# Product order in a spiking-neuron kernel on one core: four products of one weight, then four of the other

### Which function is being tuned?

```python
xn  = (x - mean) / sqrt(var + eps)          # statistics over each group of two of the 8 batches
inp = einsum('tbnd,de->tbne', xn, W_lif) + b_lif
for t in range(32):                          # scan
    mem = mem + (inp[t] - mem) / 2
    sp  = mem - 1 > 0
    mem = mem * (1 - sp)
out = x + einsum('tbnd,dp->tbnp', xn * (1 - sp), W_rec) + b_rec
# x: (32, 8, 256, 512) float32
```

### What does the change do?

The first four steps keep the old order. From the fifth step on TensorE does the four `W_lif` blocks and then the four `W_rec` blocks, where they alternated. VectorE does the four spikes, and then, per part, a piece of work for the next slab followed by an output. The work itself, its amount, the buffers and the waits stay as they were.

```diff
 # VectorE
+            def next_slab(b, q, part):
+
+                if part == 0:
+                    transpose_chunks(b, q + 1, 0)
+                elif part == 1:
+                    lo_part(b, q + 1, 0)
+                    transpose_chunks(b, q + 1, 2)
+                elif part == 2:
+                    lo_part(b, q + 1, 2)
...
             def step(b, q):
+                if has(b, q, 0):
+                    for part in range(4):
+                        spike(b, q, part)
                 for part in range(4):
-                    if has(b, q, 0):
-                        spike(b, q, part)
-                    if has(b, q, 1) and part == (0 if is_early(b, q + 1) else 1):
-                        transpose_chunks(b, q + 1, 0)
-                        if is_early(b, q + 1):
-                            transpose_chunks(b, q + 1, 2)
+                    if has(b, q, 1):
+                        next_slab(b, q, part)
                     if has(b, q, -1):
                         output(b, q - 1, part)
-                    if has(b, q, 1) and part == 1:
-                        lo_part(b, q + 1, 0)
-                        if not is_early(b, q + 1):
-                            transpose_chunks(b, q + 1, 2)
-                    if has(b, q, 1) and part == 2:
-                        lo_part(b, q + 1, 2)
                     if part == variances_after(b, q):
                         add_eps(b, q - q % 2 + 2)
...
 # TensorE
             def step(b, q):
+                if has(b, q, 0):
+                    for part in range(4):
+                        lif_product(b, q, part)
                 for part in range(4):
-                    if has(b, q, 0):
-                        lif_product(b, q, part)
                     if has(b, q, -1):
                         rec_product(b, q - 1, part)
                     if starts_pair(b, q) and part == 1:
```

More of the change, by code:

```diff
@@ L454, in add_eps, with first_step @@
                                         ALU.add).then_inc(var_eps_ready, n)
+            def next_slab(b, q, part):
[6 more added lines that the diff above has]
+                    lo_part(b, q + 1, 2)
+            def first_step(q):
+                for part in range(4):
+                    spike(0, q, part)
+                    if part == (0 if is_early(0, q + 1) else 1):
+                        transpose_chunks(0, q + 1, 0)
+                        if is_early(0, q + 1):
+                            transpose_chunks(0, q + 1, 2)
+                    if q:
+                        output(0, q - 1, part)
+                    if part == 1:
+                        lo_part(0, q + 1, 0)
+                        if not is_early(0, q + 1):
+                            transpose_chunks(0, q + 1, 2)
+                    if part == 2:
+                        lo_part(0, q + 1, 2)
+                    if part == variances_after(0, q):
+                        add_eps(0, q - q % 2 + 2)
+                    if q + 1 < GROUPS and part == (0 if q else 3):
+                        transpose_mem(q + 1)
@@ L464, in step @@
                     if has(b, q, -1):
                         output(b, q - 1, part)
-                    if has(b, q, 1) and part == 1:
-                        lo_part(b, q + 1, 0)
-                        if not is_early(b, q + 1):
-                            transpose_chunks(b, q + 1, 2)
-                    if has(b, q, 1) and part == 2:
-                        lo_part(b, q + 1, 2)
                     if part == variances_after(b, q):
                         add_eps(b, q - q % 2 + 2)
-                    if isinstance(b, int) and b + q + 1 < GROUPS and part == (0 if b + q else 3):
-                        transpose_mem(q + 1)
@@ L490, in _ @@
             for q in range(LOOP_FIRST):
-                step(0, q)
+                first_step(q)
             with dve.Fori(0, LOOPS) as i:
@@ L540, in rec_product, with first_step @@
                 last.then_inc(r_ready, 1)
+            def first_step(q):
+                for part in range(4):
+                    lif_product(0, q, part)
+                    if q:
+                        rec_product(0, q - 1, part)
+                    if starts_pair(0, q) and part == 1:
+                        means(0, q + 2)
+                    if part == variances_after(0, q):
+                        variances(0, q - q % 2 + 2)
             def step(b, q):
+                if has(b, q, 0):
+                    for part in range(4):
+                        lif_product(b, q, part)
                 for part in range(4):
-                    if has(b, q, 0):
-                        lif_product(b, q, part)
                     if has(b, q, -1):
@@ L557, in _ @@
             pe.wait_ge(wl_ready, C)
-            step(0, 0)
+            first_step(0)
             pe.wait_ge(wr_ready, C)
             for q in range(1, LOOP_FIRST):
-                step(0, q)
+                first_step(q)
             with pe.Fori(0, LOOPS) as i:
```

### Where does the old version spend its time?

The page is one execution under the profiler, slowest core; times in us unless marked ns, Lnnn a source line. Parts: engine busy times, 40 slices in busy tenths (PEclk is TensorE's granted clock), DMA queues, the critical chain, the costliest instruction groups (busy, mean ns, idle before and its releaser), DMA issues.

```text
span 2864.2 us, 37196 instructions
## 1 busy us (share of the span) xinstructions
PE 2826.6 (99%) x12548; PEld 2340.2 (82%) x12548; DVE 2295.8 (80%) x2397; ACT 1364.7 (48%) x1490; POOL 892.0 (31%) x652
## 2 busy tenths in 40 slices
PE   5999999999999999999999999999999999999999
PEld 4788888888888888888888888888888888888887
DVE  6878887888788878887888788878887888778876
ACT  5644544445445444454454444544544445445442
POOL 2333233232331332323313323233133232331331
PEclk9999999999999999999999999999999999999999
DMA  9556556555565565555655655556556555565551
GB/s 223 155 146 155 132 132 157 149 134 140 144 156 132 132 158 146 135 141 144 154 132 132 158 149 132 142 143 154 132 134 157 148 133 143 144 152 132 134 144 59
DMA packets 415840, 409.46 MB, mean 143 GB/s; under 512 B 13264, under 2 KB 283600, under 8 KB 415824
## 3 DMA queue, kind: packets, MB, share of 16 engines
q1 hardware_dynamic: 415824, 409.26, 56.8%
HBM read 274.99 MB, written 134.22 MB: 143 GB/s over the span
## 4 chain that ended last, share of the span: by engine, by line
PE 96%; SPq 2%; DVE 1%; issue 0%; DMA 0%; ACT 0%; POOL 0%; DVEq 0%; ACTq 0%; POOLq 0%
PE y_ps L523 16%; PE r_ps L539 16%; PE r_ps L537 16%; PE r_ps L538 16%; PE y_ps L524 16%; PE y_ps L525 16%; SPq L185 1%; SPq L222 1%; DMA nat_ring<-in_x_dram 0%; PE stat_ps L511 0%; PE stat_ps L507 0%; DVE xT_ps L412 0%; POOL nat_ring L267 0%; SPq L218 0%; DVE xT L426 0%
## 5 line engine op out<-in xcount | busy, mean ns | idle before, releaser
L299 ACT ACTIVATE xT<-xT_ps 128x1024 fp32r<-128x1024 f32 x254 | 261.1, 1028 | 1249.3 <-DVE xT_ps L412 1249.1
L267 POOL TENSOR_TENSOR nat_ring<-nat_ring,b_rec_bc 128x512 f32<-128x512 f32 x512 | 828.7, 1654 | 31.6 <-DMA nat_ring<-in_x_dram 31.6
L523 PE MATMUL y_ps<-xT,wl 128*128 128x512 f32 x2048 | 809.7, 395 | 3.1 <-DVE xT L426 3.1
L524 PE MATMUL y_ps<-xT,wl 128*128 128x512 f32 x2048 | 799.8, 391 | 0.0
L525 PE MATMUL y_ps<-xT,wl 128*128 128x512 f32 x2048 | 799.6, 390 | 0.0
L539 PE MATMUL r_ps<-wr,gated 128*128 128x512 f32 x2048 | 797.7, 389 | 0.0
L537 PE MATMUL r_ps<-wr,gated 128*128 128x512 f32 x2048 | 796.8, 389 | 0.5 <-DVE gated L439 0.5
L538 PE MATMUL r_ps<-wr,gated 128*128 128x512 f32 x2048 | 796.7, 389 | 0.0
L439 DVE SCALAR_TENSOR_TENSOR gated<-u,xT 128x1024 fp32r<-128x1024 f32 x512 | 665.0, 1299 | 17.5
L437 DVE TENSOR_TENSOR u<-y_ps,state 128x512 f32<-128x512 f32 x512 | 348.4, 681 | 355.3 <-PE y_ps L525 355.3
L258 POOL TENSOR_TENSOR rstd<-var_eps,minus_half 128x2 f32<-128x2 f32 (+1 forms) x65 | 45.4, 698 | 1866.0 <-DVE var_eps L453 1866.0
(11 more groups left out here) (28 smaller groups left out, 1032.4 us busy)
## 6 DMA issues: line engine op xcount, KB each, us to landing
blk_ring<-in_x_dram SPq DMA_DIRECT2D x512, 256.0 KB, 6.8
nat_ring<-in_x_dram SPq DMA_DIRECT2D x128, 1024.0 KB, 7.5
out_dram<-nat_ring SPq DMA_DIRECT2D x128, 1024.0 KB, 5.5
nat_ring<-in_L_conv_tr_mx_dram SPq DMA_DIRECT2D x16, 256.0 KB, 7.6
state<-in_L_conv_W_lif_dram SPq DMA_DIRECT2D x4, 256.0 KB, 7.2
state<-in_L_conv_W_rec_dram SPq DMA_DIRECT2D x4, 256.0 KB, 8.4
b_rec_bc<-in_L_conv_b_rec_dram SPq DMA_DIRECT2D x1, 256.0 KB, 6.7
b_lif_col<-in_L_conv_b_lif_dram SPq DMA_DIRECT2D x4, 0.5 KB, 5.7
```

The lines of the kernel that those rows point to most:

```text
L267: nc.gpsimd.tensor_tensor(rows, rows, b_rec_bc[:], ALU.add).then_inc(residual_ready, 1)
L523: nc.tensor.matmul(y_ps[e % 2][:], wl[:, 1, k, cols], hi[:, k, :], start=k == 0, stop=False)
L524: nc.tensor.matmul(y_ps[e % 2][:], wl[:, 0, k, cols], lo[:, k, :], start=False, stop=False)
```

### How fast was the old version?

| | |
|---|---|
| median of 3 runs | 2867.37 us (2864.87 to 2867.98) |
| profiled execution, its span | 2864.2 us |
| TensorE matmul busy | 2826.6 us, 99% |
| VectorE busy | 2295.8 us, 80% |
| ScalarE busy | 1364.7 us, 48% |
| GpSimd busy | 892.0 us, 31% |
| chain that ended last: TensorE | 96% |
| granted TensorE clock | 9 tenths or more in all 40 slices |
| `u`, L437: x512 | mean 681 ns |
| `gated`, L439: x512 | mean 1299 ns |
| `state` reset, L442: x256 | mean 1486 ns |
| weight load, L537: x2048 | mean 188 ns |
| idle of VectorE ahead of `u`, for `y_ps` | 355.3 us |
| idle of VectorE ahead of `output`, for `r_ps` | 74.1 us |

### What was predicted before the run?

TensorE was taken to bound the kernel, busy for all 21.80 us of a step; 0.78 us of waiting plus an estimated 0.2, about 1.0 us in each of 124 steps, adds 124 us and gives 2991 us, range 2945 to 3070.

### What happened to the run time?

Slower: a run takes 8.7% more time than it did.

The changed kernel takes 3116.93 us (median of 4 runs, 3115.53 to 3119.29) against 2867.02 us; the ratio is 1.0873, with a 95% interval of 1.0858 to 1.0889. It is 250 us slower, twice the 124 us of the forecast, and lies outside the forecast range of 2945 to 3070 us. The profiled execution spans 3113.5 us.

A forecast was written before the change was run, and what follows sets the result against it.

The forecast's parts named there:

- this mechanism: In each of 124 steps VectorE's second output ends at 19.86 us, after TensorE's fourth second-weight block is due at 19.08.
- its spike: VectorE's fourth spike: 1.86 us from first operation to state reset, 1.14 to the next operation, first transpose at 14.24 us.
- a lengthened one ahead of the outputs: A state reset lengthened on the fourth spike (mean 1.49 against 1.22 us) makes both outputs slip; loss grows, unpriced.
- as added up: VectorE's second transpose takes 1.22 and 1.25 us after the low part at 16.72; second output starts 19.19, ends 19.86.
- the lateness: TensorE's fourth block of the second weight, due at 19.08 us, waits 0.78 us for the second output ending at 19.86.
- the 0.2: Estimated extra 0.2 us on TensorE's wait, for the signal and the 0.188 us weight load that cannot run ahead.
- The other way round: VectorE waits less between transpose and low part, second output ends before 19.08, time stays 2866 us; chance of same 0.04.

### Why was the prediction wrong?

The prediction was that the change makes the kernel slower, because in each step VectorE's second output ends after TensorE wants its fourth block of the second weight to start, 1.0 us in each of 124 steps, 2991 us in all. The kernel took 3116.93 us. The direction and this mechanism held, and a second and larger cost was left out of the sum.

**The main cause.** In every second step (the plain one, in which no statistics are made) the four spikes of the new order run beside GpSimd's eight bias additions, and both engines' operations are lengthened: the state reset takes 2.31 us instead of 1.22, the four gated operations 1.32 to 1.80 instead of 1.23. Both outputs stand behind all of this, and TensorE waits for them twice in that step (1.94 and 0.79 us idle). With the additions cut to 2 of 512 columns the kernel took 2959.45 us, so they account for 157 of the 250 us. With the additions whole, but started after the spikes, it took 2976.96 us, and in the loop a pair of steps took 45.55 us instead of 48.01: the cost is the overlap and not GpSimd's work. Of the 157 us some 6 are the clock's: after twelve of the waits of 1.94 us TensorE's clock was granted at 1.2 instead of 2.4 GHz for 3.41 us, and a pair of steps with such a stretch took 0.5 us longer.

**The step that failed.** The sum took its spike from a stretch in which no addition ran (reset 1.22 us), for all steps. The prediction saw that the mean reset is 1.49 us and that a lengthened one ahead of the outputs would delay both, but it gave this no price and left it to the range, which ended at 3070 us. The trace of before held the price, in a step in which GpSimd runs its additions:

```profile
1513.98 1.77 DVE L439 SCALAR_TENSOR_TENSOR gated<-u,xT 128x1024 fp32r<-128x1024 f32 x1
1515.67 2.31 DVE L442 SCALAR_TENSOR_TENSOR state<-u 128x1024 f32<-128x1024 f32 x1
```

These are the gated operation of the second spike and the reset behind it. Together they take 1.6 us more than where no addition runs. In the trace of before TensorE never waits for them: there a spike was followed by a block of the other weight. Put ahead of both outputs they would have given 1.6 us in 62 steps, 101 us. It turned out to be 2.46 us in such a step, as all six gated and reset operations were hit and not only two.

**What held.** That VectorE's new order makes the second output late, and by about how much, was right. In the plain step with the additions started after the spikes, the second output ended 19.86 us after the step began, as added up, and TensorE's fourth block of the second weight had to wait for it. Against the kernel before, the plain step grew by 0.88 us and the statistics step by 0.62, 0.75 in the mean. That makes 93 us in 62 pairs of steps, and the run with two columns was 93 us over the kernel before.

**A term mis-sized.** The sum had 1.0 us for this wait in every step: 0.78 for the lateness and 0.2 for the signal and the weight load. In the kernel with the additions started after the spikes, the 0.2 was about right in the plain step: TensorE started 0.05 us after the output's end, and its second matmul came 0.34 us after its first instead of 0.227, 0.16 us together. The block was due at 19.17 us after the step's start and not at 19.08, so the sum came out 0.1 too high. In the statistics step the matmuls for the means stand ahead of the third block and put the fourth off to 19.29 us, and the output ended at 19.73: 0.44 us late and not 0.78. Both steps together were 0.25 us too high in the mean, 31 us in 124 steps.

**The other way round.** That VectorE would be quick enough and nothing would change did not come about: both kinds of step have a wait for an output, 172 in all in 124 steps.

**TensorE's order of blocks is not the cause.** With the additions held back, the outputs ahead of the next slab's work and the statistics earlier, but the four products of one weight still in a row, a pair of steps took 44.05 us, as before the change. That kernel took 2881.96 us in all; the 15.6 us over the kernel before lie at its start.

Which VectorE operations are lengthened beside an addition can be read from the changed kernel: the gated operation and the reset, whose inputs both lie in SBUF, are; the operation that makes `u` (one input in PSUM) stays at 0.69 us amid the additions. Where the additions were started after the spikes, they ran beside transposes (one input), low parts and outputs (one input of two in PSUM), and those stayed at 1.25, 1.23 and 0.67 us. By the Trainium skill, page "SBUF — State Buffer", section "Who interferes with whom", "A DVE instruction with two SBUF inputs contends with a GpSimd instruction that reads SBUF", and one with at most one SBUF input outside the two-port modes does not. The traces here agree, with the durations just given.

By how much an operation is lengthened follows from which of the two started first. From the timelines of GpSimd and VectorE in the changed kernel:

```profile
1636.12 2.27 POOL L241 TENSOR_TENSOR nat_ring<-nat_ring,b_rec_bc 128x512 f32<-128x512 f32 x1
1638.16 1.32 DVE L413 SCALAR_TENSOR_TENSOR gated<-u,xT 128x1024 fp32r<-128x1024 f32 x1
1638.35 2.28 POOL L241 TENSOR_TENSOR nat_ring<-nat_ring,b_rec_bc 128x512 f32<-128x512 f32 x1
```

The gated operation started while an addition ran, which ended at 1638.39, and it ended 1.09 us after that. The reset behind it started at 1639.40, while the next addition ran, took 2.31 us and ended 1.08 us after that addition's end at 1640.63. That next addition had itself started in the gated operation, which ended at 1639.48, and it ended 1.15 us after that. So an operation that starts second ends a fixed time after the end of the first, a little less than its own time alone, as if it had waited for it; the recorded duration holds that wait. So it is for all 371 VectorE operations of this trace that started during an addition (1.08 to 1.09 us) and for the 373 additions that started during one of them (1.12 to 1.16 us). The Trainium skill, page "SBUF — State Buffer", section "SBUF: two separate sides", says that whichever of the two starts first has the shared port pair for its whole instruction while the other is blocked; these times agree.

### What carries over to other kernels?

When an order that alternates two kinds of work is made into two runs, look for what the alternation spread out: here each wait on a buffer had a block of other work to hide behind, and two thirds of the loss came from an overlap that had been there before at no cost. An operation whose mean lies well above its usual duration (1.49 against 1.22 us) has a second duration; find where it occurs and put that one into the sum wherever the new order may place it ahead of the wait that counts. If a buffer's release is what TensorE waits for, put it ahead of work that is only needed in the next step, and then look for the next wait, which in this kernel was a sum of squares on ScalarE: in the changed kernel it ended at 1631.12 us, 0.4 us before TensorE used it.

### What did the runs show of the hardware?

- A VectorE operation of 128x1024 with both inputs in SBUF that started during a GpSimd addition of two SBUF tensors ended 1.08 to 1.09 us after that addition's end, up to 2.31 us instead of 1.22. An addition of 128x512 that started during such an operation ended 1.12 to 1.16 us after it and took 2.27 instead of 1.29 us. Eight additions took 13.00 us in the kernel before, 15.93 in the changed one and 10.09 when none ran beside a spike (5.05 and 5.04).
- A wait of TensorE on a buffer cost the lateness of the buffer and, in the case measured here, 0.16 us more: 0.05 from the output's end to the matmul, and 0.11 because the second matmul followed the first after 0.34 us instead of 0.227.
- The granted clock was at full speed (1.00) in most of the loop, but fell to the lower level (0.50) for 3.41 us in twelve stretches of the changed kernel, each 0.6 to 1.5 us after a wait of 1.94 us. With the additions held back or cut, where the waits in the loop were at most 0.6 us, it never fell after 137 us, and so in nearly the whole loop.
